# Relation stage of a graph network: three pairs of PSUM banks, a unit more of split-ahead, halved additions, another order

## Time and profile before

| what | us |
|---|---|
| median of 3 runs | 5656.55 (5655.66 to 5666.09) |
| the profiled execution | 5658.85, span 5656.9 |
| reductions of the relation stage (line 1344), first to last start | 3377.0 to 4383.7 |
| busy in the span: PE, DVE, ACT, POOL | 3195.0, 3447.8, 1093.4, 2702.8 |
| L1344 DVE TENSOR_REDUCE, both products, x392, busy | 184.9 + 180.0 |
| idle of DVE before these reductions, for products of line 1429 | 238.6 + 87.5 |

### The profile page before, as it was taken

One profiled execution on the slowest core, in us unless ns is written; L12 is line 12 of the kernel. 1 busy time (PEld: TensorE's weight loads), 2 busy tenths in 40 slices (PEclk: granted clock), 3 DMA queues, 4 the chain that ended last, 5 costly groups with the idle time before them and its releaser, 6 DMA issues. The chain is left out here.

```text
span 5656.9 us, 61270 instructions
## 1 busy us (share of the span) xinstructions
PE 3195.0 (56%) x18269; PEld 2526.8 (45%) x18269; DVE 3447.8 (61%) x8948; ACT 1093.4 (19%) x2473; POOL 2702.8 (48%) x2440
## 2 busy tenths in 40 slices
PE   4688585554266655355554426666666664666710
PEld 2355362222056654355554424444444654666710
DVE  4333676666444437767779966666666784444389
ACT  2123231111000002100015543333333010000211
POOL 0047877666477752477740027772000007776224
PEclk9999997656555555565555558888888555555555
DMA  1011011111411142122212211110000231111203
GB/s 29 26 29 29 24 18 25 35 35 33 153 18 19 19 20 88 62 40 39 39 31 48 50 40 20 20 20 6 1 1 1 90 113 21 19 19 18 69 25 111
DMA packets 296017, 212.83 MB, mean 38 GB/s; under 512 B 213670, under 2 KB 264824, under 8 KB 295712
## 3 DMA queue, kind: packets, MB, share of 16 engines
q1 hardware_dynamic: 151872, 90.45, 6.7%
q0 software_dynamic: 75072, 50.40, 5.7%
q10 hardware_dynamic: 68768, 68.25, 3.6%
HBM read 129.37 MB, written 79.43 MB: 37 GB/s over the span
## 5 line engine op out<-in xcount | busy, mean ns | idle before, releaser
L1061 POOL DMA_INDIRECT last_rows<-tmp_table,keep_take x391 | 426.0, 1089 | 934.2 <-SPq L1153 815.3
L1061 POOL DMA_INDIRECT l_rows<-tmp_table,keep_take x391 | 388.8, 994 | 564.9 <-POOLq L172 446.1
L519 POOL DMA_INDIRECT tmp_sorted<-sort_pay,sort_row x391 | 439.5, 1124 | 419.5 <-DVE sort_row L620 300.6
L1061 POOL DMA_INDIRECT gcn_rows<-tmp_table,keep_take x391 | 429.0, 1097 | 174.8 <-issue 118.9
L1061 POOL DMA_INDIRECT l_rows<-tmp_table,l_take x391 | 430.5, 1101 | 149.4 <-issue 118.8
L531 POOL DMA_INDIRECT tmp_sorted<-sort_cnt,sort_row x391 | 383.3, 980 | 189.9 <-issue 113.7
L598 DVE SCALAR_TENSOR_TENSOR sort_run<-psum,keep_before 128x128 f32<-128x128 f32 x782 | 172.5, 286 | 350.5 <-PE psum L761 350.5
L1419 PE MATMUL psum<-keep_identb,rel_parts 128*105 128x128 bf16 x1564 | 144.0, 245 | 399.2 <-issue 331.4
L1082 DVE TENSOR_TENSOR l_acc<-l_acc,psum 128x49 f32 (+2 forms) x1222 | 268.1, 219 | 164.8 <-PE psum L1125 8.9
L1344 DVE TENSOR_REDUCE rel_best<-psum 128x96 f32<-128x768 f32 x196 | 184.9, 956 | 238.6 <-PE psum L1429 238.6
L676 DVE SCALAR_TENSOR_TENSOR sort_run<-psum,sort_early 128x392 f32<-128x392 f32 x391 | 197.9, 562 | 217.0 <-PE psum L811 217.0
(11 more groups left out here) (328 smaller groups left out, 8936.9 us busy)
## 6 DMA issues: line engine op xcount, KB each, us to landing
flt_gate<-tmp_sorted SPq DMA_DIRECT2D x48, 208.0 KB, 2.4
tmp_table<-n_row ACTq DMA_DIRECT2D x14, 700.0 KB, 3.3
n_x<-tmp_table SPq DMA_DIRECT2D x28, 350.0 KB, 3.3
tmp_table<-sort_hot ACTq DMA_DIRECT2D x14, 686.0 KB, 4.2
sort_hot<-in_x ACTq DMA_DIRECT2D x14, 672.0 KB, 6.6
n_x<-in_x SPq DMA_DIRECT2D x14, 672.0 KB, 4.7
tmp_table<-l_acc ACTq DMA_DIRECT2D x28, 336.0 KB, 5.1
n_x<-tmp_table SPq DMA_DIRECT2D x28, 336.0 KB, 3.0
```

The lines of the kernel that those rows point to most:

```text
L519: nc.gpsimd.indirect_dma_start(out=d["sorted"], in_=pay[:, t, :], in_offset=None, out_offset=bass.IndirectOffsetOnAxis(ap=row[0][:, t:t + ...
L1061: self.nc.gpsimd.indirect_dma_start(out=self.msgs[:, j * self.S:(j + 1) * self.S], out_offset=None, in_=table, in_offset=bass.IndirectOffs ...
```

```diff
--- before.py
+++ after.py
@@ -1106,6 +1106,20 @@
             self.add(dve, self.acc[:, bass.ds(at[i], W)],
                      PSUM_OF[self.nc][:, self.banks[u % 2], i * W:(i + 1) * W], *done)
 
+    def part_adds(self, dve, u, part):
+
+        j0, n = self.tiles[u]
+        W, half = self.W, STEP // 2
+        which = range(part * half, min((part + 1) * half, n))
+        _, at = self.nc.values_load_multi_w_load_instructions(
+            self.o.at[W][0:1, u, which[0]:which[-1] + 1], engines=[self.nc.vector.engine], min_val=0,
+            max_val=(NW - 1) * W, skip_runtime_bounds_check_because="windows are below NW by their making")
+        dve.wait_ge(self.main_summed, u + 1)
+        for i, window in zip(which, at):
+            done = (self.main_added, u + 1) if i == n - 1 else (self.added, (STEP - 1) * u + i + 1)
+            self.add(dve, self.acc[:, bass.ds(window, W)],
+                     PSUM_OF[self.nc][:, self.banks[u % 2], i * W:(i + 1) * W], *done)
+
     def rest_adds(self, dve, u):
         w0, n = self.windows[u]
         W = self.W
@@ -1118,7 +1132,7 @@
         j0, n = self.tiles[u]
         W = self.W
         pe.wait_ge(self.main_hot, u + 1)
-        wait(pe, self.main_added, u - 1)
+        wait(pe, self.main_added, u - 1 if self.banks[0] != self.banks[1] else u)
         if ready is not None:
             pe.wait_ge(ready, u + 1)
         for i in range(n):
@@ -1208,9 +1222,9 @@
     with ExitStack() as ctx:
         s = Scope(nc, ctx, "rel")
         W, NK = D, NR * D
-        m = Merge(s, nc, c, order, W, acc, msgs, (6, 7), apart=False)
+        m = Merge(s, nc, c, order, W, acc, msgs, (7, 7), apart=False)
         units = ragged(NT, FOUR)
-        K, DEEP = len(units), 4
+        K, DEEP, PAIR = len(units), 5, 3
         parts = [[s.sb(f"parts{i}{k}", [P, FOUR, KS + 1], BF16) for k in range(DEEP)] for i in range(2)]
         x_rest = [s.sb(f"x_rest{k}", [P, FOUR, D]) for k in range(2)]
         h_rest, top, best = (s.sb(n, [P, FOUR, D]) for n in ("h_rest", "top", "best"))
@@ -1279,27 +1293,27 @@
                 act.wait_ge(h_rested, k + 1)
                 a(parts[0][k % DEEP][:, 0:n, KX:KS], h_rest[:, 0:n, :], ACT.Copy).then_inc(h_mid, 1)
 
-            def take(to, bank, turned, at, ready, k):
+            def take(to, turned, at, ready, k):
 
 
                 _, n = units[k]
                 act.wait_ge(turned, k + 1)
                 if k > 1:
                     act.wait_ge(multiplied, after(at, k - 2))
-                source = ps[0:KS, bank, :].bitcast(BF16).rearrange("k (i e) -> k i e", i=2)
+                source = ps[0:KS, 6, :].bitcast(BF16).rearrange("k (i e) -> k i e", i=2)
                 a(to[k % 2][:, :, 0:n * P], source[:, :, 0:n * P], ACT.Copy).then_inc(ready, 1)
 
-            for i in range(-2, K + 1):
-                if i + 2 < K:
-                    high_x(i + 2)
+            for i in range(-3, K + 1):
+                if 0 <= i + 3 < K:
+                    high_x(i + 3)
+                if 0 <= i + 1 < K:
+                    take(xT, x_turned, first_at, xT_ready, i + 1)
                 if 0 <= i < K:
                     high_h(i)
-                if i + 2 < K:
-                    mid_x(i + 2)
-                if 0 <= i + 1 < K:
-                    take(xT, 4, x_turned, first_at, xT_ready, i + 1)
+                if 0 <= i + 3 < K:
+                    mid_x(i + 3)
                 if 0 <= i - 1 < K:
-                    take(hT, 5, h_turned, second_at, hT_ready, i - 1)
+                    take(hT, h_turned, second_at, hT_ready, i - 1)
                 if 0 <= i < K:
                     mid_h(i)
 
@@ -1334,20 +1348,21 @@
                 v.tensor_tensor(parts[1][k % DEEP][:, 0:n, KX:KS], x_rest[k % 2][:, 0:n, :],
                                 parts[0][k % DEEP][:, 0:n, KX:KS], ALU.subtract).then_inc(x_parted, 1)
 
-            def choose(k, at, to):
-
-
-                for q, (i0, n) in enumerate(pairs[k]):
+            def choose(k, at, to, q):
+
+
+                if q < len(pairs[k]):
+                    i0, n = pairs[k][q]
                     x = at[k] + q
                     dve.wait_ge(multiplied, x + 1)
-                    bank = 2 * (x % 2)
+                    bank = 2 * (x % PAIR)
                     v.tensor_reduce(to[:, i0:i0 + n, :],
                                     ps[:, bank:bank + n, 0:NK].rearrange("p b (r j) -> p b j r", r=NR), AX,
                                     ALU.max).then_inc(chosen, 1)
 
-            def choose_first(k):
+            def choose_first(k, q):
                 wait(dve, h_rested, k)
-                choose(k, first_at, top)
+                choose(k, first_at, top, q)
 
             def rest_h(k):
                 _, n = units[k]
@@ -1362,9 +1377,9 @@
                 v.tensor_tensor(parts[1][k % DEEP][:, 0:n, KX:KS], h_rest[:, 0:n, :],
                                 parts[0][k % DEEP][:, 0:n, KX:KS], ALU.subtract).then_inc(h_parted, 1)
 
-            def choose_second(k):
+            def choose_second(k, q):
                 wait(dve, written, k)
-                choose(k, second_at, best)
+                choose(k, second_at, best, q)
 
             def message(k):
                 t0, n = units[k]
@@ -1372,35 +1387,36 @@
                 v.tensor_tensor(rows_of(k), best[:, 0:n, :], spread(order.norm[:, t0:t0 + n], D),
                                 ALU.mult).then_inc(written, 1)
 
-            mark(0)
-            mark(1)
-            mark(2)
-            for i in range(-2, K + 2):
+            for k in range(4):
+                mark(k)
+            for i in range(-3, K + 2):
                 if 0 <= i < K:
-                    choose_first(i)
-                if i + 2 < K:
-                    rest_x(i + 2)
-                if 0 <= i + 1 < K:
-                    low_x(i + 1)
+                    choose_first(i, 0)
                 if 0 <= i - 1 < K:
                     low_h(i - 1)
+                if 0 <= i < K:
+                    choose_first(i, 1)
+                if i >= 4 and (i - 4) // 2 < NU:
+                    m.part_adds(dve, (i - 4) // 2, i % 2)
                 if i >= 2:
-                    choose_second(i - 2)
+                    choose_second(i - 2, 0)
+                if 0 <= i + 3 < K:
+                    rest_x(i + 3)
+                if 0 <= i + 2 < K:
+                    low_x(i + 2)
+                if i >= 2:
+                    choose_second(i - 2, 1)
                 if 0 <= i < K:
                     rest_h(i)
                 if i >= 2:
                     message(i - 2)
-                if 0 <= i and 3 <= i + 3 < K:
-                    mark(i + 3)
-                if i >= 3 and i % 2 == 1:
+                if i >= 0 and i + 4 < K:
+                    mark(i + 4)
+                if i >= 3 and i % 2 == 1 and (i - 3) // 2 < NU:
                     m.main_hots(nc.vector, (i - 3) // 2)
-                if i >= 5 and i % 2 == 1:
-                    m.main_adds(dve, (i - 5) // 2)
-            done = (K + 1 - 5) // 2 + 1
-            for u in range(done, NU):
-                if u + 1 < NU and u + 1 > (K + 1 - 3) // 2:
-                    m.main_hots(nc.vector, u + 1)
-                m.main_adds(dve, u)
+            for u in range((K + 1 - 4) // 2 + 1, NU):
+                m.part_adds(dve, u, 0)
+                m.part_adds(dve, u, 1)
             dve.wait_ge(m.main_added, NU)
 
         @block.tensor
@@ -1408,11 +1424,11 @@
             t = nc.tensor
             pe.wait_ge(marked, 2 * DEEP)
 
-            def turn(k, bank, parted, ready, turned):
+            def turn(k, parted, ready, before, turned):
                 _, n = units[k]
                 pe.wait_ge(parted, k + 1)
-                wait(pe, ready, k)
-                view = ps[0:KS, bank, :].bitcast(BF16)
+                wait(pe, ready, before)
+                view = ps[0:KS, 6, :].bitcast(BF16)
                 for i in range(2):
                     for q in range(n):
                         at = (i * FOUR + q) * P
@@ -1423,28 +1439,28 @@
                 pe.wait_ge(ready, k + 1)
                 for q, (i0, n) in enumerate(pairs[k]):
                     x = at[k] + q
-                    wait(pe, chosen, x - 1)
+                    wait(pe, chosen, x - PAIR + 1)
                     for i in range(i0, i0 + n):
                         for r, (w, part) in enumerate(zip(weights, (0, 0, 1))):
-                            last = t.matmul(ps[:, 2 * (x % 2) + i - i0, 0:NK],
+                            last = t.matmul(ps[:, 2 * (x % PAIR) + i - i0, 0:NK],
                                             source[k % 2][:, part, i * P:(i + 1) * P], c[w][:, :], start=(r == 0),
                                             stop=(r == 2))
                     last.then_inc(multiplied, 1)
 
-            for i in range(-2, K + 2):
+            for i in range(-1, K + 2):
                 if 0 <= i < K:
                     product(i, first_at, xT, xT_ready, ("r1a", "r1b", "r1c"))
```

(14 more changed lines are left out.)

## The result

The changed kernel took 5485.81 us (median of 4 runs, 5480.88 to 5491.2) beside 5656.1 us for the kernel before in the same rounds: a ratio of 0.970, 95% interval 0.968 to 0.972. It is 170 us faster, and 95 us slower than forecast, outside the range of 5350 to 5470 us.

What follows compares the result with a forecast made beforehand. VectorE was taken to bound the relation stage: 14.0 + 0.9 = 14.9 us for two units instead of 20.4, so 49 x 5.5 = 270 us less, some 5 us lost at the start: 5656 - 265 = 5391 us, range 5350 to 5470.

Steps and rivals of the forecast that it cites:

- nothing of VectorE's work is removed and only its waits go: Relation stage: VectorE's work stays, 14.0 us occupied of a 20.4 us period; its waits are about 6.4 us.
- VectorE is the bound and TensorE at full clock has time to spare, 12.7 against 14.0 us: Relation stage: for two units TensorE at full clock needs about 12.7 us, less than VectorE's 14.0 us.
- the one-hot sums ahead of the next turn would hold VectorE by up to 1 us, 0.9 us in the sum: One-hot product, some 1.9 us, ahead of a turn and a product: may hold VectorE up to 1 us every second unit.
- the waits came from one spare pair of banks and eight additions in a row, and that a third pair helps because TensorE can run ahead: Relation stage: one spare bank pair and eight additions (2.55 us) leave TensorE still 5.30 us; three pairs let it run ahead.
- one bank for both kinds of transpose, and the gather, would not bind: Relation stage: one PSUM bank for both transposes costs some 4 us a unit, the gather 5.0 us; neither limits the period.
- the kernel ends slower if dense work is granted only half clock: Relation stage: TensorE at half clock needs up to 25.4 us for two units, about 5900 us in all; slower, chance 0.05.
- the start loses some 5 us: Start of the relation stage: some 5 us lost, taken off the 270 us gain.

## Why the prediction was right in its direction and wrong in its size

**The main cause of the gain of 170 us (5656 to 5486 us).** In the kernel before, TensorE's turn of the next input waited for VectorE to split that input, and the second product stood behind the turn. Once in two units the one-hot matrices, eight additions (2.55 us from 4111.08 us) and a unit's reductions, from 4109.94 to 4115.28 us, stood ahead of that split. TensorE waited 331 us in all ahead of its turns. The trace of the kernel before shows one such wait, which ends with VectorE's line 1334:

```profile
4109.94 1.22 DVE L1088 TENSOR_TENSOR rel_hot_main<-keep_main,keep_lane 128x1024 f32<-128x1024 f32 x1
...
4110.37 0.33 PE L1429 MATMUL psum<-keep_r1c,rel_xT 105*128 105x384 bf16 x1
...
4113.55 1.82 DVE L1344 TENSOR_REDUCE rel_top<-psum 128x96 f32<-128x768 f32 x2
...
4115.54 0.35 DVE L1334 TENSOR_TENSOR rel_parts<-rel_x_rest,rel_parts 128x192 bf16<-128x192 f32 x1
```

The split ends at 4115.89 us, and TensorE's turn starts at 4116.00 us, after 5.30 us of standstill. Two parts of the change loosen this, and either one alone gives most of it or all: the split one unit earlier, put alone into the kernel before, took off 138 us (ratio 0.975); all the rest of the change without the earlier split took off 181 us (ratio 0.967), as the additions then stand behind the split and the one-hot sums run while the turn waits. Together they took off 170 us, no more than the better one alone, since a new standstill came up; with that one filled by unused matmuls the kernel was 307 us faster than before.

VectorE's waits for TensorE in this stage (products and one-hot sums, from the trace of each run) tell the same in every run:

| kernel | waits, us | time, us |
|---|---|---|
| before | 327 | 5656 |
| earlier split alone | 193 | 5511 |
| changed | 162 | 5486 |
| changed, earlier split undone | 151 | 5468 |
| changed, one-hot matrices earlier | 129 | 5446 |
| changed, eight additions in one run | 49 | 5379 |
| changed, two pairs of banks | 43 | 5357 |
| changed, standstill filled | 33 | 5347 |

In the runs with the earlier split alone and undone, the kernel before took 5649 us. Each run's gain on the kernel before of its own rounds is within 14 us of the waits that went.

**That nothing of VectorE's work is removed and only its waits go: right.** The prediction counted 6.4 us of waits and 14.0 us of occupied time in two units. After the change it was 3.3 us of waits in a period of 16.6 us, so 13.3 us of occupied time.

**That VectorE is the bound and TensorE at full clock has time to spare, 12.7 against 14.0 us: right where the clock is full.** With TensorE's standstill filled by 12 unused matmuls the granted clock was 1.00, a period took 13.95 us with 0.38 us of waits in the period shown by the trace, and the kernel took 5347 us, 44 us below the forecast of 5391 us.

**That the one-hot sums ahead of the next turn would hold VectorE by up to 1 us, 0.9 us in the sum: this step failed.** The prediction reckoned with sums at full clock, 1.9 us, and put down 0.9 us of waiting in two units. VectorE waited 3.3 us, which is 49 x 2.4 = 118 us more in all; its occupied time, 13.3 us where 14.0 us was counted, gave 49 x 0.7 = 34 us of that back, which leaves 84 of the 95 us that were missing. The reason was not seen: with three pairs of banks TensorE is done with its product early, reaches the one-hot sums before VectorE has written the one-hot matrices, and stands still for some 2 us in every second unit. The clock is at the half level in most of what follows; behind a standstill of 2.05 us it was 3.40 us for the sums, 1.06 us for a turn, 0.32 us between matmuls of a product where 0.16 us is the full pace, and VectorE waited 1.64 us for the sums and 1.54 us for the product. With the standstill filled, and nothing else changed, the sums took 1.96 us; that shows the price by itself: 5486 - 5347 = 139 us.

**That the waits came from one spare pair of banks and eight additions in a row, and that a third pair helps because TensorE can run ahead: wrong.** TensorE's wait of 5.30 us was one for the split, as said above. The changed kernel with two pairs took 5357 us, 129 us less than with three, at a granted clock of 0.98. In the new order two pairs suffice to hide a product behind a reduction, and the third gathers TensorE's spare time into one place: ahead of the sums it stood still for 0.77 us with two pairs and for some 2 us with three. Halving the additions was no gain beside it either: with all eight in one run the kernel took 5379 us, 107 us less, and the standstill ahead of the sums was mostly 1.0 to 1.7 us. With the earlier split alone in the old order TensorE did wait for a bank, 163 us in all; whether a third pair pays there was not tried.

**That one bank for both kinds of transpose, and the gather, would not bind: right.** TensorE waited 1.8 us in the whole stage for a copy ahead of a turn, and VectorE issued 260 instructions in 140 us while the gather ran and 258 behind its end.

**That the kernel ends slower if dense work is granted only half clock: it named the half clock, but the wrong trigger.** The prediction gave about 5900 us for that case. Of the runs the one with the densest TensorE work (137 of 140 us busy) had the full clock throughout; the changed kernel, with 121 to 123 us busy and a hole in every period, had 0.80. This agrees with the Trainium skill, page "TensorE: Matmul & The Clock Gate", section "What's actually happening", which says that the slow clock is the default and that activity releases it.

**That the start loses some 5 us: right in size.** The first product began 5.6 us later; the prediction gave no reason for it.

What stays open: why the clock stays at 0.98 with two pairs of banks, where TensorE stands still for 0.48, 0.18 and 0.77 us close together, and falls where the one-hot matrices are made earlier in the kernel with three pairs, where it stands still for 0.57 to 1.24 us and 0.79 us. The latter took 5446 us. How two pairs and one run of additions would do together, and which part of the new order carries how much of the 181 us, was not tried.

## What to carry to other kernels

Where an engine is freed to run ahead, ask where it will stop next, and how long: slack that was spread over several short waits can be gathered into one standstill, and on TensorE that can cost more than it saves (2.05 us of standstill made 3.2 us of waits on VectorE). If the granted clock does not rise when a change makes TensorE's work denser, look for the hole in the period, and compare the time of the first matmuls behind it with the same ones elsewhere; a few unused matmuls in the hole price it in one run. When several parts of a change are meant to shorten the same wait, do one alone and undo it alone: here each of two parts gave most of the gain alone, and in the new order a third pair of banks was a loss.

## What the runs showed of the hardware

- The level of TensorE's clock followed what it had just done. After 2.05 us of standstill the sums took 3.40 us (2.07 to 3.62 us over the stage); with 12 matmuls in that place, and nothing else changed, they took 1.96 us.
- A standstill need not be long. With two of 0.58 and 0.78 us, a pair of tiles apart, the clock fell during the sums (2.21 us, and the turn behind them 1.06 us); with two of 0.76 and 0.79 us the sums took 2.79 us. With 1.21 us ahead of them in another kernel the sums took 1.96 us. The Trainium skill, page "TensorE: Matmul & The Clock Gate", section "A second HAM failure mode: psum-queue depth-cycling", tells of a kernel in which short pauses between groups of matmuls made the clock swing between its two levels; these rows agree with that.
- Work for nothing can be free: 12 matmuls of 384 columns in each period, 564 in all, made the kernel 139 us faster than the changed kernel.
